# Cross-attention into a small MLP stack on one Trainium2 core: who makes the remainders in the last head pair

**Trace summary.** One profiled execution on the slowest core, in us unless ns is written; L12 is line 12 of the kernel. 1 busy time (PEld: TensorE's weight loads), 2 busy tenths in 40 slices (PEclk: granted clock), 3 DMA queues, 4 the chain that ended last, 5 costly groups with the idle time before them and its releaser, 6 DMA issues.

```text
span 523.7 us, 15268 instructions
## 1 busy us (share of the span) xinstructions
PE 497.5 (95%) x5678; PEld 390.4 (75%) x5678; DVE 407.7 (78%) x725; ACT 384.2 (73%) x730; POOL 332.8 (64%) x295
## 2 busy tenths in 40 slices
PE   4988899999999999999999999999999999889997
PEld 3547568876887688868886888688868888756796
DVE  6994988778877887788778877887788657768774
ACT  3678767887788778877887789778877898327511
POOL 8687746884678567956785678567955799500000
PEclk9999999999999999999999999999999999999999
DMA  8867941415131513240324132413331320000000
GB/s 239 208 144 203 269 108 25 100 44 120 30 91 45 120 24 90 53 115 18 91 64 105 27 83 71 97 28 82 80 89 34 76 58 3 2 1 1 1 2 20
DMA packets 25194, 40.08 MB, mean 77 GB/s; under 512 B 4528, under 2 KB 9392, under 8 KB 25136
## 3 DMA queue, kind: packets, MB, share of 16 engines
q1 hardware_dynamic: 25136, 39.23, 30.3%
HBM read 13.79 MB, written 0.26 MB: 27 GB/s over the span
## 4 chain that ended last, share of the span: by engine, by line
PE 76%; DVE 16%; issue 4%; ACT 3%; DMA 1%; POOL 0%; ACTq 0%; DVEq 0%
PE bank L1092 12%; PE bank L1077 12%; PE bank L1106 9%; PE bank L1147 9%; PE bank L1163 9%; PE bank L1148 8%; PE bank L1173 5%; DVE max_part L723 4%; PE bank L1379 3%; DVE kv_hi L672 3%; DVE v L763 2%; PE bank L1387 1%; PE bank L1324 1%; PE bank L1057 1%; PE bank L1193 1%
## 5 line engine op out<-in xcount | busy, mean ns | idle before, releaser
L492 POOL TENSOR_TENSOR probs_lo<-probs,probs_hi 128x512 f16<-128x512 f32 x248 | 291.9, 1192 | 113.3 <-ACT probs_hi L546 109.5
L541 ACT ACTIVATE probs<-bank 128x512 f32<-128x512 f32 x256 | 154.7, 604 | 52.0 <-PE bank L1148 40.5
L723 DVE TENSOR_REDUCE max_part<-bank 128x1 f32<-128x512 f32 x256 | 165.8, 684 | 17.9 <-PE bank L1106 17.9
L546 ACT ACTIVATE probs_hi<-bank 128x512 f16<-128x512 f32 x248 | 149.4, 602 | 0.0
L1147 PE MATMUL bank<-q_both,k_st 128*128 128x256 f16 x512 | 125.8, 273 | 5.1 <-DVE q_both L783 3.2
L1148 PE MATMUL bank<-q_both,k_st 128*128 128x256 f16 x512 | 125.6, 272 | 0.0
L1163 PE MATMUL bank<-v,probs_hi 128*128 128x129 f16 x1024 | 99.3, 220 | 2.0 <-DVE probs_hi L868 2.0
L1106 PE MATMUL bank<-k_hi,q_pad 128*128 128x512 f16 x256 | 93.9, 378 | 2.5 <-DVE max_part L723 2.2
L1163 PEld LDWEIGHTS bank<-v,probs_hi 128*128 128x128 f16 x1024 | 76.6, 98 | 25.1 <-DVE probs_hi L868 3.0
L1173 PE MATMUL bank<-v,probs_lo 128*128 128x65 f16 x1024 | 71.1, 193 | 0.6 <-POOL probs_lo L492 0.4
L1148 PEld LDWEIGHTS bank<-q_both,k_st 128*128 128x128 f16 x512 | 49.9, 98 | 16.2
(11 more groups left out here) (183 smaller groups left out, 769.8 us busy)
## 6 DMA issues: line engine op xcount, KB each, us to landing
k_st<-k_hi SPq DMA_DIRECT2D x128, 128.0 KB, 2.3
k_st<-k_lo SPq DMA_DIRECT2D x64, 128.0 KB, 2.3
kv_raw<-in_w_kv SPq DMA_DIRECT2D x9, 256.0 KB, 2.7
w_sb<-in_w SPq DMA_DIRECT2D x1, 1280.0 KB, 13.2
q_raw<-in_w_q SPq DMA_DIRECT2D x9, 128.0 KB, 2.5
probs<-in_ctx_main SPq DMA_DIRECT2D x2, 512.0 KB, 5.9
probs<-in_ctx_tail SPq DMA_DIRECT2D x4, 256.0 KB, 6.6
v<-in_ctx_main SPq DMA_DIRECT2D x2, 512.0 KB, 10.0
```

Of the source, the lines that this page charges most:

```text
L492: pool.tensor_tensor(probs_lo[:, t % PROBS, :], probs[:, t % PROBS, :], probs_hi[:, t % PROBS, :], ALU.subtract).then_inc(lo_ready, 1)
L541: act.activation(probs[:, t % PROBS, :], score_b[t % 2][:, :], ACT.Exp).then_inc(probs_ready, 1)
L546: act.activation(probs_hi[:, t % PROBS, :], score_b[t % 2][:, :], ACT.Exp).then_inc(hi_ready, 1)
L723: dve.tensor_reduce(max_part[:, j % 4, j // 4:j // 4 + 1], banks[j % len(banks)][:, :], AX_X, ALU.max).then_inc(max_taken, 1)
```

**Old kernel.**

| what | before |
|---|---|
| median of 3 runs | 524.55 us (524.55 to 525.2) |
| the profiled execution: its own time / its span | 525.43 us / 523.7 us |
| TensorE busy | 497.5 us (95%) |
| VectorE busy | 407.7 us (78%) |
| ScalarE busy | 384.2 us (73%) |
| GpSimd busy | 332.8 us (64%) |
| stretch 427 to 453 us (26 us): TensorE / VectorE / ScalarE / GpSimd busy | 23.07 / 18.18 / 21.52 / 24.67 us |
| granted TensorE clock | 1.00 of full speed in the whole span |

**Computes.**

```python
def _L0_xattn_ref(x, context, Wq, Wk, Wv, Wo, bo):
    q = heads(x @ Wq)
    k = heads(context @ Wk)
    v = heads(context @ Wv)
    scores = jnp.einsum('bhid,bhjd->bhij', q, k) * scale
    attn = jax.nn.softmax(scores, axis=-1)
    out = jnp.einsum('bhij,bhjd->bhid', attn, v)
    ...
    return out @ Wo + bo
...
x = x + _L0_xattn_ref(_layernorm(x, axis=-1), ctx_768, Wq, Wk, Wv, Wo, bo)
x = x + _L0_attn_ref(_layernorm(x, axis=-1), w_attn, w_proj)
x = x + _L0_ffn_ref(_layernorm(x, axis=-1), ...)
```

**Patch.** In steps 8 to 31 of the last pair GpSimd no longer makes remainders: VectorE makes all 24. VectorE also keeps eight of the copies to half precision, now in steps 9, 12, ..., 30 instead of 10, 13, ..., 31; ScalarE makes the other 16. The semaphores that the readers wait on are counted accordingly.

```diff
         def of_dve(t):
-            return (t - HEAD) % DVE_TURN == DVE_TURN - 1
+            return (t - HEAD) % DVE_TURN == 1
 
         def wait_lo(engine, p, t, last):
 
             if not last or t < HEAD:
                 engine.wait_ge(lo_ready, p * TILES + t + 1)
-            elif of_dve(t):
-                engine.wait_ge(lo_dve_ready, (t - HEAD) // DVE_TURN + 1)
             else:
-                engine.wait_ge(lo_ready, p * TILES + t + 1 - (t - HEAD) // DVE_TURN)
+                engine.wait_ge(lo_dve_ready, t - HEAD + 1)
 
         def wait_hi(engine, p, t, last):
...
             elif of_dve(t):
                 engine.wait_ge(hi_dve_ready, (t - HEAD) // DVE_TURN + 1)
             else:
-                engine.wait_ge(hi_ready, p * TILES + t + 1 - (t - HEAD) // DVE_TURN)
+                engine.wait_ge(hi_ready, p * TILES + t + 1 - (t - HEAD + 1) // DVE_TURN)
...
                 for t in range(HEAD):
                     step(i + 1, t)
-            for t in range(HEAD, TILES):
-                if not of_dve(t):
-                    step(PAIRS - 1, t, last=True)
-
             def inverse_std(h, count):
...
             for p in range(PAIRS - 1):
                 turn(p, p % 2)
 
-            for t in range(HEAD + DVE_TURN - 1, TILES, DVE_TURN):
+            for t in range(HEAD, TILES):
                 n = (PAIRS - 1) * TILES + t + 1
-                dve.wait_ge(probs_ready, n)
-                dve.wait_ge(hi_weighed, n - PROBS)
+                if of_dve(t):
+                    dve.wait_ge(probs_ready, n)
+                    dve.wait_ge(hi_weighed, n - PROBS)
+                    dve.tensor_copy(probs_hi[:, t % PROBS, :], probs[:, t % PROBS, :]).then_inc(hi_dve_ready, 1)
+                wait_hi(dve, PAIRS - 1, t, True)
                 wait_lo(dve, PAIRS - 1, t - PROBS, True)
-                dve.tensor_copy(probs_hi[:, t % PROBS, :], probs[:, t % PROBS, :]).then_inc(hi_dve_ready, 1)
-                wait_hi(dve, PAIRS - 1, t, True)
                 dve.wait_ge(lo_weighed, n - PROBS)
                 dve.tensor_tensor(probs_lo[:, t % PROBS, :], probs[:, t % PROBS, :], probs_hi[:, t % PROBS, :],
                                   ALU.subtract).then_inc(lo_dve_ready, 1)
```

**Predicted.** ScalarE and TensorE, sharing two score banks, were taken to bound steps 8 to 31 of the last pair; 0.57 us from the loop and 1.36 us from the end, together 1.9 us, gave 522.6 us (range 521.8 to 523.9).

**Effect.** Run time stayed within half a per cent, down by 0.38%.

The changed kernel took 523.87 us (median of 22 runs, 522.08 to 527.01), the kernel before 525.75 us (median of 22 runs, 524.55 to 528.18; its 524.55 us above is the median of the first three of them). The ratio of the times is 0.9962, 95% interval 0.9949 to 0.9975: about 2.0 us faster (1.3 to 2.7 us). The profiled execution's span fell from 523.7 to 521.7 us.

What follows compares the result with a forecast made beforehand.

Steps and rivals of the forecast that it cites:

- The loop stays as it is: Last pair, steps 8 to 31: ScalarE and TensorE, sharing two score banks, still take 2.77 us per three steps.
- VectorE keeps up: Steps 8 to 31: VectorE alone needs 2.50 us per three steps, under the loop's 2.77 us.
- The way to a slower kernel: Steps 8 to 31: waits between VectorE's four instructions make three steps 3.05 us, last remainder 453.4 us, 525.2 us in all.
- The loop's part: From step 8 to the last exponential: it starts at 449.06 us instead of 449.63, 0.57 us saved.
- The end's part: After the last exponential starts: about 1.8 us until the last remainder ends instead of 3.16, 1.36 us saved.

**Why the prediction was right, and what it left out.**

The forecast was 522.6 us (521.8 to 523.9), 1.9 us faster than the first three runs of the kernel before; measured were 523.87 us, at the top of the range, beside 525.75 us for the kernel before. The difference was right, with 1.3 to 2.7 us as its measured interval. The level was 1.3 us too low, because the forecast started from the first three runs of the kernel before, and the median of all its 22 runs is 1.2 us higher; that the changed kernel's time still lies in the range, by 0.03 us, is luck.

**The main cause.** Out of steps 8 to 31 of the last pair went GpSimd's work on SBUF, the on-chip memory that holds these tiles. While both engines worked there VectorE's copies and remainders had taken longer, and GpSimd's remainders too (1.44 us each, against 1.14 for its last ones after the change). With the remainders moved to VectorE and its copies left in their old steps, the stretch from exponential 8 to the last remainder shrank by 1.69 us (24.93 to 23.24 us), 88% of the full change's 1.93 us. With GpSimd given as many subtractions on tiles of its own, which nobody waits for, a copy of VectorE went from 0.41 us while GpSimd was idle to 1.37 us while it worked, a remainder from 0.69 to 1.53 us, and the kernel's span grew by 11.8 us. The Trainium skill, "SBUF — State Buffer", section "SBUF: two separate sides", says that VectorE and GpSimd share a pair of ports, and that of an instruction of VectorE with two inputs in SBUF and one of GpSimd that reads SBUF the first holds it until it is done while the other fully blocks. The traces agree: in the kernel with only the copies shifted, a copy of VectorE ended at 448.64 us, GpSimd's next subtraction began at 448.65, and the remainder that VectorE began at 448.67 lasted 1.68 us, longer by 0.99 us than alone, nearly the 1.14 us that a subtraction of GpSimd takes after the change.

**The loop stays as it is: right.** The prediction held that ScalarE, TensorE and the two score banks bound the steps at 2.77 us for three, whoever makes the remainders. After the change a turn takes 2.77 us with the same 0.21 us of idle time on ScalarE.

**VectorE keeps up: right.** Forecast were 2.50 us of work per turn; measured were 2.48 us. The way to a slower kernel, 3.05 us per turn through waits between VectorE's instructions, didn't happen: they follow each other within 0.03 us (a copy's end at 438.20 us, the next remainder at 438.23).

**The loop's part, 0.57 us: right in size, 0.58 us measured, but not taken apart.** The prediction had it from counting turns. It is 0.47 us that the kernel before lost in its first turns, where VectorE's first two copies met GpSimd at work and took 1.46 and 1.20 us, and 0.12 us from the shift of the copies, which is what exponential 31 gained on the kernel with only the remainders moved (21.31 to 21.19 us after exponential 8). So what delayed the loop were lengthened copies, while the prediction named the lengthening of remainders alone. With GpSimd away only from step 20 on, the 0.47 us stayed and 1.23 us were gained.

**The end's part, 1.36 us: right in size, 1.35 us measured, and right that the last remainder ends it.** From the start of exponential 31 to the end of remainder 31 it took 1.81 us instead of 3.16, where about 1.8 had been forecast. The prediction let the last remainder set the end, and it does so in both kernels: TensorE starts on it 0.05 us after it is done (452.84 us before, 450.78 us after). The profile's chain of waits leads from ScalarE's copy to TensorE after the change, but TensorE's weight loads pause from 450.60 to 450.78 us, until remainder 31 has ended at 450.73.

What the prediction left out is that GpSimd was late as well. In the kernel before, GpSimd's own last remainder, that of step 30, ended at 452.24 us, and TensorE waited 0.37 us for it (TensorE's last products before the change; start us, us):

```profile
452.30 0.30 PE L1173 MATMUL bank<-v,probs_lo 128*128 128x65 f16 x4 [0.37 <-POOL probs_lo L492]
452.84 0.29 PE L1173 MATMUL bank<-v,probs_lo 128*128 128x65 f16 x4 [0.25 <-DVE probs_lo L871]
```

Had VectorE alone been quicker at the end, with GpSimd as late as it was, the last remainder would have come at most 452.79 - 452.24 = 0.55 us earlier (an estimate from these rows). The rest of the 1.35 us needed GpSimd's remainders to come earlier too; no run separates the two. Beside VectorE GpSimd needed 443.61 - 440.75 = 2.86 us for its two remainders of a turn, more than the loop's 2.77; at the 1.14 us that its last ones take after the change, two would be 2.28 us.

**What the shift of the copies is worth.** The prediction gave it no price of its own. It depends on GpSimd: with GpSimd away it brought 0.24 us (23.24 to 23.00 us); with GpSimd at work it cost 0.73 us (24.93 to 25.66 us), because each copy then fell into one of GpSimd's subtractions, took 1.3 us, and made TensorE wait 0.46 us. The two parts of the change don't add up: alone they give 1.69 us less and 0.73 us more, together 1.93 us less. By whole-kernel times the shift alone can't be told from no change (ratio 0.9998, 0.9982 to 1.0014).

**What to carry to other kernels.**

Work split between VectorE and GpSimd on tiles in SBUF may not run side by side: here 16 instructions of VectorE took 18.18 us beside GpSimd, and 32 took 19.48 us without it, so that VectorE took over GpSimd's 16 remainders for 1.30 us more of busy time. Look for one instruction of the same shape with two durations, and for which engine was at work beside the longer one; then take the short duration as the price when you sum up whether one engine can do it all within the loop that really bounds the stage. Where a chain of waits ends in matmuls, look at the starts of the weight loads too: a gap there can show a wait that the modelled ends of the matmuls cover. Price the two parts of a change together, since a change in which step an instruction falls can be a gain or a loss depending on what runs beside it.

**What was not expected of the hardware.**

A copy from SBUF to SBUF, with a single input, is held up by GpSimd too, and for how long depends on where it starts. Without GpSimd it takes 0.41 to 0.42 us. Two of GpSimd's subtractions in the kernel before, each with the copy of VectorE that started in it (start us, us):

```profile
440.75 1.60 POOL L492 TENSOR_TENSOR probs_lo<-probs,probs_hi 128x512 f16<-128x512 f32 x1
442.00 0.64 DVE L868 CAST probs_hi<-probs 128x512 f16<-128x512 f32 x1 [0.66 <-ACT probs L541]
...
449.34 1.60 POOL L492 TENSOR_TENSOR probs_lo<-probs,probs_hi 128x512 f16<-128x512 f32 x1
450.30 0.93 DVE L868 CAST probs_hi<-probs 128x512 f16<-128x512 f32 x1 [0.37 <-ACT probs L541]
```

One copy started 1.25 us after its subtraction, the other 0.96 us, and both ended 1.89 us after it. With the copies shifted alone a copy started 0.58 us after a subtraction (446.75 and 447.33 us), took 1.31 us, and again ended 1.89 us after it. So the copies of the kernel before grew longer from turn to turn, from 0.43 us in step 16 to 0.93 us in step 31: GpSimd's two subtractions of a turn took 2.86 us (443.61 - 440.75) against 2.77 us for the loop's turn, so each copy started about 0.09 us earlier in its subtraction than the one before.

Late copies also went with a lower clock: in the kernel with GpSimd busy beside it, TensorE made no product from 434 to 436 us while it waited for a copy, and its granted clock was 0.50 of full speed, the level of 1.2 GHz, from 436.5 to 439.5 us, where it was 1.00 throughout the stretch of the changed kernel.
